# Graph attention over sorted edges: seven nodes share one chunk lookup, end states are fetched in groups of 14, and the last 26 steps run as 13, 9 and 4

**Profile.** The page is one execution under the profiler, slowest core; times in us unless marked ns, Lnnn a source line. Parts: engine busy times, 40 slices in busy tenths (PEclk is TensorE's granted clock), DMA queues, the critical chain, the costliest instruction groups (busy, mean ns, idle before and its releaser), DMA issues.

```text
span 4955.9 us, 14358 instructions
## 1 busy us (share of the span) xinstructions
PE 777.3 (16%) x1453; PEld 390.6 (8%) x1453; DVE 2412.0 (49%) x2384; ACT 1368.3 (28%) x1021; POOL 3712.2 (75%) x3530
## 2 busy tenths in 40 slices
PE   5321111111111111111111111111111111111100
PEld 3310000000000000000000000000000000000000
DVE  7337454545445454454544545445454454544543
ACT  7013232222322222222222322223222232222320
POOL 6667777777777777777777777777777777777766
PEclk9555555555555555555555555555555555555555
DMA  7234444343443434434344343433434434343353
GB/s 250 90 132 119 140 123 128 114 137 114 126 125 114 137 114 128 123 115 137 114 127 123 114 136 114 129 121 115 137 114 128 122 115 136 114 131 120 116 170 104
DMA packets 171831, 627.97 MB, mean 127 GB/s; under 512 B 72897, under 2 KB 73666, under 8 KB 155426
## 3 DMA queue, kind: packets, MB, share of 16 engines
q0 software_dynamic: 115936, 252.37, 21.0%
q1 hardware_dynamic: 55874, 375.39, 20.1%
HBM read 382.66 MB, written 244.86 MB: 127 GB/s over the span
## 4 chain that ended last, share of the span: by engine, by line
POOL 70%; issue 24%; another core or an unknown queue 2%; ACT 2%; DVE 1%; PE 0%; DMA 0%; POOLq 0%; ACTq 0%; DVEq 0%; SPq 0%
POOL slots L308 69%; ACT pen L375 1%; DVE pen L482 0%; PE ae L792 0%; DVE slots L496 0%; ACT big L392 0%; ACT slots L391 0%; POOL tdst_scratch L311 0%; ACT R L421 0%; PE wexp L785 0%; DMA state_scratch<-R 0%; DVE V L636 0%; DVE slots L501 0%; DMA cols<-in_cols_dram 0%
## 5 line engine op out<-in xcount | busy, mean ns | idle before, releaser
L308 POOL DMA_INDIRECT slots<-rows_scratch,idx x3224 | 3421.5, 1061 | 1066.5 <-issue 1066.5
L803 PE MATMUL ae<-eab,w_att 128*128 128x416 f32 x992 | 650.6, 829 | 3796.2 <-DMA eab<-in_ea_dram 2539.1
L603 DVE TENSOR_TENSOR z<-slots,big 128x104 f32<-128x104 f32 (+1 forms) x125 | 43.1, 345 | 2116.3 <-DMA slots<-rows_scratch,idx 1887.3
L636 DVE TENSOR_TENSOR_SCAN V<-A,V 128x1848 f32<-128x1848 f32 x248 | 993.7, 4007 | 35.4 <-issue 4.8
L421 ACT COPY R<-V 128x1716 f32<-128x1716 f32 x248 | 777.8, 3136 | 339.1 <-DVE V L636 196.7
L417 ACT ACTIVATE A<-D 128x1848 f32<-128x1848 f32 x246 | 419.7, 1706 | 744.7 <-DVE V L636 410.3
L803 PEld LDWEIGHTS ae<-eab,w_att 128*128 128x128 f32 x992 | 296.0, 313 | 4150.4 <-issue 3384.4
L626 DVE TENSOR_TENSOR V<-slots,wexp 128x1716 f32<-128x1716 f32 x125 | 404.8, 3239 | 22.4 <-issue 21.0
L626 DVE TENSOR_TENSOR V<-slots,extra 128x1716 f32<-128x1716 f32 x123 | 398.2, 3237 | 22.0 <-issue 16.3
L438 ACT ACTIVATE wexp<-D 128x104 f32<-128x104 f32 x62 | 16.2, 261 | 1092.5 <-DVEq L621 628.8
L438 ACT ACTIVATE extra<-D 128x104 f32<-128x104 f32 x61 | 15.9, 261 | 1063.2 <-DVEq L621 631.2
(11 more groups left out here) (168 smaller groups left out, 602.3 us busy)
## 6 DMA issues: line engine op xcount, KB each, us to landing
state_scratch<-R SPq DMA_DIRECT2D x123, 1768.0 KB
eab<-in_ea_dram SPq DMA_DIRECT2D x126, 832.0 KB
slots<-rows_scratch,idx POOLq DMA_INDIRECT x3224
rows_scratch<-slots SPq DMA_DIRECT2D x14, 476.0 KB
tdst_scratch<-eab SPq DMA_DIRECT2D x4, 1612.0 KB
big<-tdst_scratch SPq DMA_DIRECT2D x8, 806.0 KB
big<-in_x_t_dram SPq DMA_DIRECT2D x14, 448.0 KB, 4.3
big<-in_x_dram SPq DMA_DIRECT2D x7, 896.0 KB
```

Of the source, the lines that this page charges most:

```text
L308: pool.indirect_dma_start(buf, None, table, bass.IndirectOffsetOnAxis(ap=index, axis=0)).then_inc(done, 16)
L636: nc.vector.tensor_tensor_scan(V[:, v, :], a_all, V[:, v, :], 0.0, ALU.mult, ALU.add).then_inc(scanned, 1)
L803: last = mm(ps_ae[k][:, 0:KB * Q], w_att[:, a * P:(a + 1) * P], eab[:, k, a * KB * Q:(a + 1) * KB * Q], start=a == 0, stop=a == 3)
```

**Starting point.**

| | before |
|---|---|
| median of 3 runs (lowest to highest) | 4975.68 us (4975.63 to 4978.6) |
| the profiled execution | 4962.95 us, span 4955.9 us |
| GpSimd (POOL) busy | 3712.2 us, 75% of the span |
| VectorE (DVE) busy | 2412.0 us, 49% |
| ScalarE (ACT) busy | 1368.3 us, 28% |
| TensorE (PE) busy | 777.3 us, 16% |
| chain that ended last | POOL 70%, issue 24% |
| gathers of source rows in the loop | 3224, 1061 ns each, 3421.5 us busy, 1066.5 us idle before them, put down to issue |

**Task.**

```python
h = jnp.maximum(_layernorm(x, axis=-1), 0.0)
h = (node_features @ W_node.T).reshape(num_nodes, H, HD)
e = (edge_features @ W_edge.T).reshape(num_edges, H, HD)
att = jnp.sum(jnp.concatenate([h[src], h[tgt], e], axis=-1) * a, axis=-1)
att = jnp.where(att > 0, att, 0.2 * att)
m = jnp.maximum(jax.ops.segment_max(att, tgt, num_segments=num_nodes), 0.0)
ex = jnp.exp(att - m[tgt])
denom = jax.ops.segment_sum(ex, tgt, num_segments=num_nodes) + (num_edges - deg)[:, None] * jnp.exp(-m)
w = ex / denom[tgt]
x = x + jax.ops.segment_sum(w[:, :, None] * h[src], tgt, num_segments=num_nodes)
```

**Change tried.** The chunks of `dst` are 1,024 of 403 entries instead of 512 of 806. ScalarE counts chunks, and GpSimd gathers a chunk row, for every seventh node only (14 instead of 99). All seven nodes of a group are counted within that row, by VectorE for six groups and by ScalarE for eight. A node whose edges begin in a later chunk is covered in another way: for each chunk and each of the six node numbers above the last one of the chunk before it, VectorE counts positions in its own edges (48 counts of 403), 8 indirect scatters write them to a scratch table, which is loaded back, and the larger of the two positions is taken. The node-feature work on ScalarE is no longer interleaved with chunk counts, `dst` is loaded ahead of the features, and the penalty row `pen_a` is made after the last projection copy. The positions are handed to the 98 scatters in three batches. The last pair of blocks is worked off in pieces of 13, 9 and 4 steps instead of 13 and 13. The 98 end states are gathered, normalised and stored in groups of 14, the last ones 8, 4 and 2, with three buffers, instead of 14 groups of 7.

```diff
+LAST = ((0, KB), (KB, 9), (KB + 9, KB - 9))
...
-CL = 512
-CE = P * T // CL
+CHUNKS = 8
+CL = P * CHUNKS
+CE = T // CHUNKS
...
-RING = 8
 PIECES = 8
 PT = T // PIECES
-COUNTS = (0, 2, 4, 7, 12, 20, 29, 38, 47, 56, 65, 74, 83, 92, 99)
+FOLLOW = NG - 1
+LOOKED_UP = (0, 2, 4, 7, 10, 14)
+BATCHES = ((0, 4), (4, 9), (9, 14))
+BY_ACT = (2, 3, 6, 7, 8, 11, 12, 13)
...
+OUT = 14
+OUTS = ((0, 14), (14, 28), (28, 42), (42, 56), (56, 70), (70, 84), (84, 92), (92, 96), (96, 98))
...
             sp.dma_start(last_b[:, :], lasts.broadcast_to([P, CL])).then_inc(loaded_lasts, 16)
             sp.dma_start(cols[:, :], cols_c).then_inc(loaded_lasts, 16)
+            sp.dma_start(chunk_s, chunk_ends).then_inc(loaded_chunks, 16)
             for a, b in ((w_raw, w_node), (we_raw, we2), (a_sb, a_blk), (centre, centre_c), (ident, ident_c)):
                 sp.dma_start(a[:, :], b).then_inc(loaded_w, 16)
             sp.dma_start(w_ext[:, 0:D], w_node_t).then_inc(loaded_w, 16)
+            sp.dma_start(dst_s, dstf).then_inc(loaded_dst, 16)
...
             sp.wait_ge(filled, 1)
+            sp.dma_start(heads_d[0:NP, :].rearrange("(p w) j -> p (w j)", p=P), fill[:, 0:W * FOLLOW]).then_inc(heads_filled, 16)
             for k in range(H):
                 sp.wait_ge(centre_done, 8 + k)
                 sp.dma_start(td_rows[:, k * T:(k + 1) * T], fill).then_inc(tdst_filled, 16)
+            sp.wait_ge(heads_put, 16 * CHUNKS)
+            sp.dma_start(heads, heads_d[0:NP, :].rearrange("(p w) j -> p (w j)", p=P)).then_inc(heads_loaded, 16)
+            sp.wait_ge(put_ready, 1)
+            sp.dma_start(cnt[0:P - 1, W:W + 1], cnt[1:P, 0:1]).then_inc(next_count, 16)
...
-                    for v in range(2):
-                        sp.wait_ge(copied, p + 1 + v)
-                        a, b = (p * 2 + v) * (KB * ROW), (p * 2 + v + 1) * (KB * ROW)
-                        sp.dma_start(state_rows[:, a:b], R[:, 1, v * KB:(v + 1) * KB, :].rearrange("p t r -> p (t r)")).then_inc(store_dma[1], 16)
+                    for e, (o, n) in enumerate(LAST):
+                        sp.wait_ge(copied, p + 1 + e)
+                        a = (p * PB + o) * ROW
+                        sp.dma_start(state_rows[:, a:a + n * ROW], R[:, 1, o:o + n, :].rearrange("p t r -> p (t r)")).then_inc(store_dma[1], 16)
...
-            for k in range(W + 1):
-                if k in COUNTS:
-                    pool.wait_ge(chunk_ready, COUNTS.index(k) + 1)
-                if k >= RING:
-                    pool.wait_ge(chunk_used, k - RING + 1)
-                gather(ring[:, k % RING, :], dst16[:, :], chunk_i[:, k:k + 1], chunk_dma[k % RING])
+            nc.gpsimd.tensor_tensor(half_n[:, :], cols[:, 0:W], minus_half[:, 0:1].broadcast_to([P, W]), ALU.add).then_inc(half_done, 1)
+
+            for g in range(STEPS):
+                if g in LOOKED_UP:
+                    pool.wait_ge(chunk_ready, LOOKED_UP.index(g) + 1)
+                gather(ring[:, g, :], dst16[:, :], chunk_i[:, g:g + 1], chunk_dma[g])
+            pool.wait_ge(heads_filled, 16)
+            pool.wait_ge(heads_ready, 1)
+            for c in range(CHUNKS):
+                scatter(heads_d[:, :], head_i[:, c:c + 1], head_pos[:, c * FOLLOW:(c + 1) * FOLLOW], heads_put)
             pool.wait_ge(tdst_filled, 64)
             for g in range(STEPS):
-                pool.wait_ge(put_ready, 1 if g < STEPS - 1 else 2)
+                pool.wait_ge(put_ready, sum(g >= a for a, b in BATCHES))
                 pool.wait_ge(rows_ready, g + 1)
...
+                    done = gather_end[sum(j >= o for o, n in LAST) - 1] if at_end(it, q) else gather_dma[q % 2]
+                    gather(slots[:, k, :], rows[:, :], idx[:, q // 2, k:k + 1], done)
...
-            pool.wait_ge(val_done, BLOCKS)
+            pool.wait_ge(val_done, BLOCKS - 2 + len(LAST))
             gather(s_first[:, :], state_d[:, :], fe_i[:, 0:1], fix_gather)
-            for g in range(STEPS):
-                if g >= 7:
-                    pool.wait_ge(group_done, g - 6)
-                for n in range(NG):
-                    k = g * NG + n
-                    gather(slots[:, k % 49, :], state_d[:, :], get_i[:, k:k + 1], get_dma[g])
+            for g, (a, b) in enumerate(OUTS):
+                if g >= 3:
+                    pool.wait_ge(group_done, g - 2)
+                for k in range(a, b):
+                    gather(slots[:, g % 3 * OUT + k - a, :], state_d[:, :], get_i[:, k:k + 1], get_dma[g])
             pool.wait_ge(fix_ready, 1)
-            pool.wait_ge(stored, 16 * STEPS)
+            pool.wait_ge(stored, 16 * len(OUTS))
             scatter(out[:, :], fix_i[:, 0:1], x_first[:, :], fix_dma)
...
             def count_chunks(m):
-                a, b = COUNTS[m], COUNTS[m + 1]
-                for k in range(a, b):
-                    nc.scalar.activation(junk_a[k % 9], last_b[:, :], ACT.Sign, bias=half_n[:, k:k + 1], scale=-1.0, accum_out=sgn[:, k:k + 1])
+                a, b = LOOKED_UP[m], LOOKED_UP[m + 1]
+                for g in range(a, b):
+                    nc.scalar.activation(junk_a[g % 4], last_b[:, :], ACT.Sign, bias=half_n[:, g * NG:g * NG + 1], scale=-1.0, accum_out=sgn[:, g:g + 1])
                 act.drain()
                 nc.scalar.activation(chunk_i[:, a:b], sgn[:, a:b], ACT.Copy, bias=CL / 2.0, scale=0.5).then_inc(chunk_ready, 1)
...
+            def count_group(g):
+                act.wait_ge(chunk_dma[g], 16)
+                for n in range(NG):
+                    k = g * NG + n
+                    nc.scalar.activation(junk_c[n], ring[:, g, :], ACT.Sign, bias=half_n[:, k:k + 1], scale=-1.0, accum_out=sgn_w[:, k:k + 1])
+                act.drain()
+                nc.scalar.activation(within[:, g * NG:(g + 1) * NG], sgn_w[:, g * NG:(g + 1) * NG], ACT.Copy, bias=CE / 2.0, scale=0.5).then_inc(act_counted, 1)
+
+            for m in range(2):
                 count_chunks(m)
             copy_weights()
+            for m in range(2, len(LOOKED_UP) - 1):
+                count_chunks(m)
             for g in range(STEPS):
                 node_step(g)
-                if g < 9:
-                    count_chunks(g + 5)
+            count_group(BY_ACT[0])
             deviation(0)
             deviation(1)
+            for g in BY_ACT[1:]:
+                count_group(g)
...
-            def count_within(k):
-                dve.wait_ge(chunk_dma[k % RING], 16 * (k // RING + 1))
-                nc.vector.tensor_scalar(junk_v[k % RING], ring[:, k % RING, :], cols[:, k:k + 1], None, ALU.is_lt, ALU.add,
-                                        accum_out=within[:, k:k + 1]).then_inc(chunk_used, 1)
+            def count_within(k, spare=0):
+                g = k // NG
+                dve.wait_ge(chunk_dma[g], 16)
+                nc.vector.tensor_scalar(junk_v[k % NG + spare], ring[:, g, :], cols[:, k:k + 1], None, ALU.is_lt, ALU.add, accum_out=within[:, k:k + 1])
+
+            def count_groups(a, b, after_last):
+                for g in range(a, b):
+                    if g not in BY_ACT:
+                        dve.drain()
+                        for n in range(g in starts, NG):
+                            count_within(g * NG + n)
+                if after_last:
+                    starts.append(b)
+                    count_within(b * NG, NG)
+
+            def chunk_heads():
+                prev, last = chunk_s[:, 0:CHUNKS], chunk_s[:, CHUNKS:2 * CHUNKS]
+                base, spare = cols[:, W + 4:W + 4 + CHUNKS], cols[:, W + 4 + CHUNKS:W + 4 + 2 * CHUNKS]
+                by_j = lambda t: t.rearrange("p (c j) -> p c j", j=FOLLOW)
+                dve.wait_ge(loaded_lasts, 32)
+                dve.wait_ge(loaded_chunks, 16)
+                for j in range(FOLLOW):
+                    nc.vector.tensor_scalar(by_j(bound)[:, :, j], prev, float(j + 1), None, ALU.add)
+                nc.vector.tensor_tensor(head_ok, last, prev, ALU.is_gt)
+                nc.vector.scalar_tensor_tensor(head_n, prev, 1.0, spare, ALU.add, ALU.subtract)
+                dve.drain()
+                nc.vector.tensor_tensor(head_n, head_n, head_ok, ALU.mult)
+                dve.drain()
+                nc.vector.tensor_tensor(head_i[:, :], head_n, spare, ALU.add)
+                dve.wait_ge(loaded_dst, 16)
+                for j in range(FOLLOW):
+                    dve.drain()
+                    for c in range(CHUNKS):
+                        k = c * FOLLOW + j
+                        nc.vector.tensor_scalar(junk_v[c], dst_s[:, c * CE:(c + 1) * CE], bound[:, k:k + 1], None, ALU.is_lt, ALU.add,
+                                                accum_out=below[:, k:k + 1])
+                dve.drain()
+                nc.vector.tensor_tensor(by_j(head_pos), by_j(below), base.rearrange("p (c j) -> p c j", j=1).broadcast_to([P, CHUNKS, FOLLOW]),
+                                        ALU.add).then_inc(heads_ready, 1)
+
+            def latest_heads():
+                to = head_max.rearrange("p (g n) -> p g n", n=NG)
```

(152 more changed lines are left out.)

160 lines of the change are left out of this document (83 added, 77 removed).

**Outcome.** Faster: a run takes 1.7% less time than it did.

The kernel became faster: 4895.2 us median (4 runs, 4888.8 to 4898.5) against 4977.14 us (4 runs, 4975.63 to 4981.23), a ratio of 0.9833 with a 95% interval of 0.9816 to 0.985. That is 82 us by the medians. The two profiled executions differ by 70.5 us of span, 4955.9 and 4885.4: the profiled execution of the kernel before took 4962.95 us, 13 us less than the shortest of its other runs, while that of the changed kernel took 4893.56 us, close to its median. What follows splits the 70.5 us; where the other 12 us of the medians lie, no trace shows.

A forecast was written before the change was run, and what follows sets the result against it. The prediction took GpSimd's serial stream of indirect DMAs to bound the kernel. Savings of 64 us ahead of the loop, 7 us in the last chain and 3 us at the output sum to 74 us, giving 4902 us, range 4880 to 4930.

The forecast's parts named there:

- the forecast total, 74 us: Whole kernel: 64 us ahead of the loop, 7 us at the last chain, 3 us at the output's last group.
- The head: Ahead of the loop: fewer gathers and counts let the features set the first scatter, at 97 us instead of 161, 64 less.
- its terms of 32, 50, 10 and 8 us: Up to first scatter: chunk counts end near 32, centring and variances 50, fills' slowing 10, deviation, first positions and projection 8.
- ScalarE's chunk counts: Ahead of the loop: 99 counts of 70.0 us become 14 near 18 us; chunk counts end near 32 us.
- Centring and variances: Ahead of the first scatter, after the chunk counts: about 50 us, slowed some 10 by the target table's fills.
- Deviation, first positions and first projection: Between the variances and the first scatter: they follow in 8 us.
- Scatters and loop: Behind the first scatter: the scatters keep their 143 us and the loop its length.
- The strongest contrary case: Head and tail: row stores and scatters stall each other, eating 64 us; tail waits for three buffers; 4990 us; slower 0.02.
- The tail: Behind the loop: 7 us from the last chain's 4 steps instead of 13, 3 us from the output's smaller last group.
- the 7 us forecast for it: Last chain, 4 steps not 13: scan 4.01 to about 1.3 us, others alike; first end-state gather 7 us sooner relative to loop.
- The output's smaller last group: At the kernel's end: a last group of 2 columns, not 7, saves 3 us.
- two chains side by side: Ahead of the loop: GpSimd free near 60 us, so the features, not the lookups, set the start of the scatters.

**Why the prediction was right, and where it was not.**

The prediction was 4902 us; the kernel takes 4895.2 us. The main cause of the gain is that GpSimd gathers 14 chunk rows instead of 99 ahead of the target-term scatters, with the counting shrunk along with them: the first scatter moved from 161.1 to 91.2 us, 69.8 of the 70.5 us that the two traces differ by. With the tail's changes undone the kernel took 4893.7 us, as fast as with them. Head and tail missed their forecasts in opposite directions, so it is partly luck that the forecast total, 74 us, lies so near.

**The head was forecast at 64 us less and gave 69.8.** The forecast had the lookups drop out and the node features take over as what sets the first scatter, at 97 us. That is what happened: with all 146 counts of chunk rows and chunk heads left out, the first scatter came only 6.7 us sooner, and with 51 us of VectorE counting put back only 19.9 us later. The sizes in that sum were off both ways (its terms of 32, 50, 10 and 8 us make 100, not 97). ScalarE's chunk counts were to end at 32 us and ended at 24.0. Centring and variances were given 50 us, and 10 more for being slowed by the fills of the target table. They took 54.8 us, to 78.8, and the fills, issued from 56.2 to 65.8 us, slowed nothing: the groups beside them took 3.07 us each, as those behind them. What did slow a part was the clock, which the forecast had not reckoned with: four groups ran at half the full granted clock, some 12 us by the sizes given in the last section. Deviation, first positions and first projection took 12.4 us instead of 8; without ScalarE's counts among them they took 8.8.

**Scatters and loop were forecast unchanged, and were.** 144.7 and 144.5 us from first scatter to the loop's first gather; 4487.7 and 4489.3 us for the loop. The strongest contrary case, that scatters and row stores would eat the gain, did not come: the waits for projections inside the scatters were 19.2 us before and 16.7 us after.

**The tail was forecast at 10 us less and gave about 2.** This step failed. The forecast scaled the last piece's scan, product, decay and copy from 13 steps to 4 and took the sum as saved. Of the 7 us forecast for it, 2.3 came. The durations did shrink: the scan from 4.01 to 1.53 us, the product from 3.24 to 1.05, the copy from 3.14 to 1.14. But the 9-step piece ahead of it kept VectorE busy until 4729.6 us, 4.5 us after the loop's last gather, where the last piece of before had started 2.1 us after it; and the new last piece had gaps that no wait explains. Timeline of the kernel before, start of its last piece:

```profile
4795.57 0.25 DVE L603 TENSOR_TENSOR z<-slots,big 128x52 f32<-128x52 f32 x1 [8.21 <-DMA slots<-rows_scratch,idx]
```

Of the changed kernel, the scan of the 9-step piece and then the last piece:

```profile
4726.66 2.91 DVE L734 TENSOR_TENSOR_SCAN V<-A,V 128x1320 f32<-128x1320 f32 x1
...
4733.53 0.18 DVE L715 SCALAR_TENSOR_TENSOR D_end<-pen_end,dm 128x16 f32<-128x16 bf16 x1 [2.68 <-issue]
4734.92 0.19 ACT L471 ACTIVATE extra<-D 128x16 f32<-128x16 f32 x1 [3.02 <-DVEq L718]
...
4735.14 1.05 DVE L723 TENSOR_TENSOR V<-slots,extra 128x528 f32<-128x528 f32 x1 [1.43 <-issue]
...
4737.73 1.53 DVE L734 TENSOR_TENSOR_SCAN V<-A,V 128x660 f32<-128x660 f32 x1 [1.12 <-issue]
```

2.68, 1.43 and the 1.12 before the scan make 5.2 us. ScalarE's last copy ended 15.4 us after the loop's last gather, and 15.5 us after it with two pieces of 13 put back: no gain in the chain at all, only a shorter store, 1.6 us in all. The output's smaller last group was to save 3 us. Groups of 14 with three buffers cost the gathers of states one wait of 1.94 us for VectorE and saved 1.3 to 1.8 us at the end; they cancel.

**What the forecast took for granted of the gathers is the larger lesson.** It treated GpSimd's gathers and the features as two chains side by side, of which the longer sets the start. Beside a stream of gathers put back into the new head, behind the chunk heads' scatters and with results not used, they were not side by side. With 42 chunk-row gathers back the first scatter came at 141.8 us, with 85 at 197.6: 50.5 and 106.4 us later, where 42 and 85 times their 1.25 us make 52.5 and 106.3. About the whole of the stream is added. Meanwhile TensorE and ScalarE came to a feature group (centring, square and variance of seven nodes of each partition, 3.07 us undisturbed) mostly only every 10 to 50 us. It was so with 85 gathers of 16 of a row's 403 entries (first scatter at 207.8 us), with 42 gathers beside the first groups instead of the later ones (149.1 us), and with the fills of the target table out of the way (groups again up to 42 us apart). So in the new head it is the stream of indirect DMAs as such, neither its bytes nor its place nor the fills.

Two things stay open. What holds the other engines was not isolated. The Trainium skill ("Runtime: NRT & Kernel Launch", section "Instruction fetch mechanics") says that each engine's sequencer refills its instruction memory in blocks through a DMA queue of its own; the traces do show one packet at a time on the instruction queues, and in the run with 85 gathers none between 64 and 176 us, but groups moved again at 112 and 163 us without one, so no run here shows late instructions to be the reason. Its trace narrows this down: SyncE's second fill and ScalarE's ninth group, which wait for the same signal of TensorE, began together at 112.17 and 112.18 us, 58 us after the records of the matmuls behind that signal end, so the delay lies with that signal and not with ScalarE's own instructions; why it is late stays open. And the kernel before had the same stream and yet passed 12 of its 14 groups beside it, six of them 8 to 11 us behind the one before, with ScalarE counting chunks between them; only its twelfth and thirteenth group show waits of this kind, 3.39 and 9.62 us, at the end of the stream. For this reason the part of the 69.8 us that each change has (fewer gathers, less counting, the groups no longer interleaved with chunk counts) can't be given: gathers put back into the new head cost more than they had cost in the old one.

**What to carry to other kernels.**

Read off what an engine waits for when its work shrinks, and name the chain that takes over; that gave the head within 6 us, with single terms off by up to 10 us that partly cancelled. Before a stream of indirect DMAs is called hidden behind other engines' work, put a part of it back and look whether the others keep their pace. A last piece made smaller is worth what its chain ends sooner, not what its instructions lose: here 9 of 13 steps fewer in it gave 1.6 us, as the piece ahead of it and gaps between small instructions took their place.

**What the runs showed of the hardware.**

Of the 85 gathers of 128 rows that were put back, each took GpSimd 0.94 to 0.99 us, with 0.30 us to the next: the median was 0.944 us with 32 bytes a row (16 int16 entries) and 0.947 us with 806. The Trainium skill ("DMA: Bandwidth & Descriptors", section "SWDGE vs HWDGE vs iDMA") says that software on GpSimd computes the descriptors of such DMAs; a cost that doesn't change with the bytes agrees.

TensorE's granted clock was half in one stretch of the changed kernel's head and full in the next (columns: stretch, length, busy us of PE, PEld, DVE, ACT, POOL, granted clock, DMA share, GB/s):

```profile
30.00:50.00 20.00, 20.00 (x59) 13.96 (x58) 18.50 (x67) 5.18 (x6) 6.82 (x7) 0.50 0.11 35
50.00:76.00 26.00, 26.00 (x159) 20.02 (x157) 0.21 (x1) 15.16 (x18) 0.97 (x1) 1.00 0.66 267
```

0.50 is the level of 1.2 GHz and 1.00 that of 2.4 GHz. TensorE had waited 6.17 us, from 19.60 to 25.77 us, for the first feature group; the groups then took 5.97 us at the lower level and 3.07 us at the upper. With TensorE now on the path this is a cost: four groups at 2.9 us more each, by estimate some 12 us. The mean granted clock from 30 to 50 us was 0.66 in the run with the tail's changes undone, whose variances were done 2.4 us sooner, and 0.96 in that with 52 of VectorE's counts put back, where the groups of that stretch took 3.07 us.

In the run with 85 gathers put back, SyncE and ScalarE, which waited for the same signal of TensorE, went on at 112.17 and 112.18 us, 58 us after the records of its matmuls end (54.11 us). Undisturbed, in the changed kernel, ScalarE's next group began at 62.37 us, 0.04 us after the records of its matmuls end.
